# Softmax sums and shared gates inverted on ScalarE, as exp of minus the logarithm

**Profiler page.** How to read it: one execution, slowest core, us unless ns; L and a number is a source line. 1 busy time by engine, 2 the same in 40 slices (tenths; PEclk the granted TensorE clock), 3 DMA queues, 4 the chain that set the end, 5 groups by cost and what they waited for, 6 DMA issues and landing times. The chain is left out here.

```text
span 3573.7 us, 61644 instructions
## 1 busy us (share of the span) xinstructions
PE 3211.0 (90%) x20366; PEld 1661.6 (46%) x20366; DVE 2111.2 (59%) x5862; ACT 1218.6 (34%) x2823; POOL 1669.2 (47%) x924
## 2 busy tenths in 40 slices
PE   4567999999999999999999999999999998787997
PEld 2333434444444444444444444444444444355775
DVE  6853344466646664666466646664666467655655
ACT  3661333333333332333233323333333233311111
POOL 5740345355435553555355535553555356543332
PEclk8878999999999999999999999999999998878999
DMA  5872300112121101010101010101010100206996
GB/s 178 307 267 63 108 31 1 45 48 79 52 75 34 37 14 57 16 37 13 55 19 37 13 55 19 37 13 55 19 37 13 54 19 13 77 1 184 258 256 146
DMA packets 123825, 253.64 MB, mean 71 GB/s; under 512 B 38844, under 2 KB 41532, under 8 KB 121072
## 3 DMA queue, kind: packets, MB, share of 16 engines
q1 hardware_dynamic: 79168, 200.36, 16.8%
q0 software_dynamic: 44048, 49.26, 5.4%
q10 hardware_dynamic: 288, 0.00, 0.0%
HBM read 144.61 MB, written 202.16 MB: 97 GB/s over the span
## 5 line engine op out<-in xcount | busy, mean ns | idle before, releaser
L979 POOL TENSOR_TENSOR a_first_probs<-a_first_probs,a_probs 128x2048 f32<-128x2048 f32 (+2 forms) x256 | 950.3, 3712 | 936.8 <-ACT a_probs L1064 845.1
L1234 DVE CUSTOM_DVE_ANT_0 a_unused<-a_ps_ring,a_work 128x512 bf16<-128x512 f32 (+3 forms) x1536 | 779.1, 555 | 818.1 <-PE a_ps_ring L1574 814.0
L1064 ACT ACTIVATE a_probs<-a_ps_ring 128x512 f32<-128x512 f32 (+3 forms) x1280 | 508.4, 473 | 373.5 <-PE a_ps_ring L1608 266.8
L1598 PE MATMUL a_ps_ring<-a_k_t,a_q_t 32*128 32x512 f32 (+3 forms) x3072 | 434.1, 535 | 87.3 <-DVE a_row_max L1234 64.3
L1574 PE MATMUL a_ps_ring<-a_q_t,a_k_t 32*128 32x512 f32 (+3 forms) x3072 | 389.1, 545 | 14.5 <-DVE a_row_max L1234 12.5
L990 POOL DMA_INDIRECT d_slots<-a_rows,a_place_i x349 | 347.1, 994 | 78.8 <-issue 70.7
L986 POOL TENSOR_TENSOR a_attn_t<-a_attn_t,a_sum_inv 128x512 f32<-128x512 f32 x64 | 81.9, 1280 | 483.6 <-DVE a_sum_inv L1249 483.5
L1598 PEld LDWEIGHTS a_ps_ring<-a_k_t,a_q_t 32*128 32x128 f32 x3072 | 153.8, 184 | 288.2 <-issue 128.3
L1574 PEld LDWEIGHTS a_ps_ring<-a_q_t,a_k_t 32*128 32x128 f32 x3072 | 144.0, 188 | 281.8 <-issue 255.4
L1621 PE MATMUL a_ps_heads<-a_probs,a_values 128*32 128x512 f32 (+3 forms) x2560 | 265.6, 488 | 0.0
L1562 PE MATMUL a_ps_dense<-a_work,a_q_w 128*128 128x512 f32 x512 | 242.0, 616 | 16.4 <-PEq L142 7.5
(11 more groups left out here) (284 smaller groups left out, 4364.4 us busy)
## 6 DMA issues: line engine op xcount, KB each, us to landing
d_hidden<-e_hidden SPq DMA_DIRECT2D x7, 2048.0 KB, 8.2
d_normed_t<-e_normed_t SPq DMA_DIRECT2D x7, 2048.0 KB, 12.2
a_work<-d_normed_t SPq DMA_DIRECT2D x7, 2048.0 KB
a_hidden<-d_hidden SPq DMA_DIRECT2D x56, 256.0 KB, 2.8
out<-a_hidden SPq DMA_DIRECT2D x56, 256.0 KB
d_slots<-a_rows SPq DMA_DIRECT2D x32, 408.8 KB, 5.9
x_rows<-d_slots SPq DMA_DIRECT2D x32, 408.8 KB
x_w_gate<-w_gate SPq DMA_DIRECT2D x16, 512.0 KB
```

The lines of the kernel that those rows point to most:

```text
L979: nc.gpsimd.tensor_tensor(total_of, total_of, probs_of(m)[:, :, 0:width], ALU.add).then_inc(added, 1)
L1064: nc.scalar.activation(probs_of(m)[:, h, 0:width], score_bank(m, h)[:, 0:width], ACT.Exp).then_inc(exp_done, 1)
L1234: nc.vector.tensor_tensor_reduce(unused[:, (HG * k + h) % N_UNUSED, 0:width], row_bank(k, h)[:, 0:width], decay[:, at:at + width], 1.0, NE ...
L1598: nc.tensor.matmul(score_bank(m, h)[:, 0:width], q_t[st.g][dims, j * P:(j + 1) * P], k_t[st.g][dims, i0:i0 + width], start=True, stop=False)
```

**Starting point.**

- time, median of 3: 3526.29 us (3517.07 to 3528.06)
- profiled execution, span: 3573.7 us
- PE (TensorE) busy: 3211.0 us, 90%
- DVE (VectorE) busy: 2111.2 us, 59%
- POOL (GpSimd) busy: 1669.2 us, 47%
- ACT (ScalarE) busy: 1218.6 us, 34%
- DVE reciprocals of the sums, L1249: x256, 229.7 us, 928 ns each
- DVE reciprocals of the gates, L1395: x56 in the steps, median 1721 ns

**Task.**

```python
C = jax.nn.softmax(S, axis=-1)                 # 16 heads, S masked and with a decay by distance
attn = jnp.einsum('hij,hjd->hid', C, V)
h = h + attn @ o_w.T + o_b
...
si = jax.nn.silu(h @ sg.T) * (h @ su.T)        # the shared unit, on every token
si = jnp.clip(si, -10.0, 10.0)
shared = si @ sd.T
```

**Modification.** ScalarE reads the sums from PSUM with the function Ln, where it copied them before, and a second ScalarE instruction turns them into exp(-ln) in SBUF. For the shared gates, the instruction that added 1 to exp(-g) now takes Ln of it with bias 1, and one more takes exp of minus that. VectorE's reciprocals of both go, in the steps and in the tail. GpSimd waits for one signal for each half of the sums, not for four.

```diff
--- before.py
+++ after.py
@@ -539,14 +539,11 @@
 SOFT_SUM_AT = {True: (7, 1), False: (6, 1)}
 CHOOSE_AT = {True: (8, 1), False: (8, 1)}
 COUNT_AT = {True: (10, 0), False: (10, 0)}
-INVERT_GATE_AT = ((7, 1), (9, 1))
 GATE_AT = {True: ((7, 1), (10, 1)), False: ((7, 1), (10, 1))}
 RSTD_AT = {True: 3, False: 1}
 SOFT_PLUS_AT = {True: 6, False: 6}
 ROOT_AT = {True: 7, False: 8}
 LATE_SUMS_AT, LATE_MAXIMA_AT, EARLY_SUMS_AT, EARLY_MAXIMA_AT = (1, A), (2, A), (5, A), (5, B)
-PIECES = 4
-LATE_INVERT, EARLY_INVERT = (1, 1, 4, 4), (6, 8, 8, 9)
 LATE_MULTIPLY, EARLY_MULTIPLY = 5, 10
 PRODUCT_AT = {True: (7, 10), False: (9, 11)}
 N_PROLOGUE = 2 * N_PROJ + 1
@@ -982,7 +979,7 @@
 
                 heads = attn_t[:, g, half_cols(half)]
                 pool.wait_ge(heads_taken, 2 * s + half + 1)
-                pool.wait_ge(sums_inverted, PIECES * (2 * s + half + 1))
+                pool.wait_ge(sums_inverted, 2 * s + half + 1)
                 nc.gpsimd.tensor_tensor(heads, heads, sum_inv[half][:], ALU.mult).then_inc(heads_done, 1)
 
             def scatter_one(place_i, rows, k):
@@ -1080,7 +1077,9 @@
 
                 wait_from_1(act, heads_done, 2 * s + half - 1)
                 act.wait_ge(use.full, use.n + 1)
-                nc.scalar.activation(sum_inv[half][:], use.bank[:], ACT.Identity).then_inc(use.free, 1)
+                nc.scalar.activation(sum_inv[half][:], use.bank[:], ACT.Ln).then_inc(use.free, 1)
+                act.wait_ge(use.free, use.n + 1)
+                nc.scalar.activation(sum_inv[half][:], sum_inv[half][:], ACT.Exp, scale=-1.0).then_inc(sums_inverted, 1)
 
             def take_maxima(p, half, use):
 
@@ -1104,7 +1103,9 @@
                 nc.scalar.activation(inner_t[:, m, :], use.bank[:, 0:2 * P], ACT.Exp, scale=-1.0).then_inc(gate_e_made, 1)
                 nc.scalar.activation(gate_up, use.bank[:], ACT.Identity).then_inc(use.free, 1)
                 act.wait_ge(gate_e_made, MC * x + m + 1)
-                nc.scalar.activation(inner_t[:, m, :], inner_t[:, m, :], ACT.Identity, bias=1.0).then_inc(gate_e_done, 1)
+                nc.scalar.activation(inner_t[:, m, :], inner_t[:, m, :], ACT.Ln, bias=1.0).then_inc(gate_e_done, 1)
+                act.wait_ge(gate_e_done, MC * x + m + 1)
+                nc.scalar.activation(inner_t[:, m, :], inner_t[:, m, :], ACT.Exp, scale=-1.0).then_inc(gate_inverted, 1)
 
             def soft_parts(k, use):
 
@@ -1242,12 +1243,6 @@
                 cols = max_cols[:, tiles, :].rearrange("p i (h d) -> p i h d", d=HD)[:, :, :, 0]
                 nc.vector.tensor_tensor(cols, row_max[:, tiles, :, 0], row_max[:, tiles, :, 1], ALU.max).then_inc(max_done, 1)
 
-            def invert_sums(half, piece, use):
-
-                cols = slice(piece * HALF // PIECES, (piece + 1) * HALF // PIECES)
-                dve.wait_ge(use.free, use.n + 1)
-                nc.vector.reciprocal(sum_inv[half][:, cols], sum_inv[half][:, cols]).then_inc(sums_inverted, 1)
-
             def add_residual(t, i, use):
                 dve.wait_ge(residual_in[i % 2], 16 * (NT // 2 * t + i // 2 + 1))
                 dve.wait_ge(use.full, use.n + 1)
@@ -1388,11 +1383,6 @@
                         chain.done(nc.vector.tensor_tensor(counts_b[:], counts_b[:], k.chosen_b[:, j, :], ALU.add))
                         chain.wait()
                     dve.sem_inc(counts_summed, 1)
-
-            def invert_gate(x, m, inner_t):
-
-                dve.wait_ge(gate_e_done, MC * x + m + 1)
-                nc.vector.reciprocal(inner_t[:, m, :], inner_t[:, m, :]).then_inc(gate_inverted, 1)
 
             def gate(x, m, inner_t, gate_up, use, chain):
 
@@ -1430,16 +1420,12 @@
                     normalise(x, here, [rows[st.g % 2][:, j, 0:D] for j in range(2)], [tile[:] for tile in hidden], norm)
                 if (m, after) == SOFT_SUM_AT[first]:
                     soft_sum(x, here, dense(st.number("route", 0)), chain)
-                if (m, after) == INVERT_GATE_AT[0]:
-                    invert_gate(x, 0, inner_t)
                 if (m, after) == GATE_AT[first][0]:
                     gate(x, 0, inner_t, gate_up[0], dense(st.number("up", 0)), chain)
                 if (m, after) == CHOOSE_AT[first]:
                     choose(x, here, chain)
                 if (m, after) == COUNT_AT[first]:
                     count_chosen(here, chain)
-                if (m, after) == INVERT_GATE_AT[1]:
-                    invert_gate(x, 1, inner_t)
                 if (m, after) == GATE_AT[first][1]:
                     gate(x, 1, inner_t, gate_up[1], dense(st.number("up", 1)), chain)
 
@@ -1461,11 +1447,6 @@
                         row_maxima(st.s + 1, m)
                     if m in NARROW:
                         add_narrow(st, m)
-                    for piece in range(PIECES):
-                        if m == LATE_INVERT[piece] and not st.first:
-                            invert_sums(1, piece, dense(st.number("sums", 1)))
-                        if m == EARLY_INVERT[piece]:
-                            invert_sums(0, piece, dense(st.number("sums", 0)))
                     if st.t is not None:
                         tail_events(st, m, 1, norm, chain)
                     take_dense(st, m, C, chain)
@@ -1486,7 +1467,6 @@
                           [late_hidden[i] for i in tiles], chain)
 
             def late_gate(q, m, chain):
-                invert_gate(LATE_X + q, m, late_inner[q])
                 gate(LATE_X + q, m, late_inner[q], late_gate_up[q][m], late("up", m, q), chain)
 
             for n in range(N_PROJ, 2 * N_PROJ):
@@ -1497,12 +1477,8 @@
             chain = Chain(dve, late_step, 0)
             add_late(1, late("out", 1))
             add_late(0, late("out", 0))
-            invert_sums(1, 0, late("sums", 1))
-            invert_sums(1, 1, late("sums", 1))
             late_stats(1, chain)
-            invert_sums(1, 2, late("sums", 1))
             add_late(2, late("out", 2))
-            invert_sums(1, 3, late("sums", 1))
             late_stats(0, chain)
             add_late(3, late("out", 3))
             late_stats(3, chain)
```

**Outcome.** Change in run time: +0.38%.

| | before | changed |
|---|---|---|
| time, median (range) | 3528.06 us (3517.07 to 3536.23), 7 runs | 3543.11 us (3530.0 to 3546.9), 7 runs |
| ratio to before | | 1.0038, 95% interval 1.002 to 1.0056 |
| mean granted TensorE clock | 0.950 (median of 14 runs made with the experiments) | 0.954 |
| profiled execution, span | 3573.7 us; a second one 3529.2 us | 3538.4 us |

The forecast was 3510 us, and the range ended at 3538 us: both missed.

A forecast was written before the change was run, and what follows sets the result against it. The prediction took TensorE to bound the attention stage's steady steps, standing still only in short waits. From 3526 us it took 40 us, added 28 us and took 4 us for the tail: 3510 us, range 3478 to 3538 us.

The forecast's parts named there:

- VectorE's relief in the steady steps: Attention steps: without the reciprocals TensorE waits less for row maxima, some 1.5 us a step, about 40 us in all.
- 4 us in the tail: Last scatters wait 7.56 us for VectorE's places; VectorE sheds over 5 us ahead of them, 4 us counted back.
- ScalarE's second passes: Extra dependent ScalarE passes for sums and gates, seen by TensorE as 1.0 us a step, about 28 us over 28 steps.
- 0.6 us a step at the route: Route projection: the sums' second pass delays ScalarE's copy of the row shifts, and TensorE with it, by about 0.6 us.
- 0.2 us each at two row scores: Row scores: the gate's extra 0.42 us pass precedes their exponentials; half counted, twice a step, 0.4 us a step.
- 0.76 us of idle time: Route projection before the change: TensorE said to start it after 0.76 us idle, once ScalarE has copied the row shifts.
- VectorE's backlog: Tenth and eleventh groups of a step: VectorE, behind with sums and a gate, makes TensorE wait 1.50 us for row maxima.
- slower case: Routing work keeps row maxima late: 11 us back, passes cost 39 us, ending at 3550 us; slower by over 0.3%: chance 0.18.

**Why the prediction was wrong.**

It forecast 3510 us as a sum: 40 us back from VectorE's relief in the steady steps, 4 us in the tail, and 28 us lost to ScalarE's second passes. The kernel took 3543.1 us, 15 us more than before.

**The main cause: one exponential ahead of one copy.** ScalarE's second pass over the early half of the sums works in SBUF, but in ScalarE's order it stands ahead of the copy of the row shifts. That copy empties the one PSUM bank that TensorE's route projection needs. With the exponential moved behind the copy and everything else of the change kept, the kernel took 3508.2 us, 35 us less than the changed kernel and 19 us less than the kernel before (ratio 0.9949, interval 0.993 to 0.9967). The place of that one instruction, not the move to ScalarE, turned the gain into a loss.

**The cost was rightly placed and too small.** The prediction put 0.6 us a step at the route; the trace shows 0.58 us in most of 27 steps, 15.7 us in all. It put 0.2 us each at two row scores behind the gates' passes. These groups took 0.90 us in place of 0.71 us and 1.60 us in place of 1.36 us, but in only 18 of the 25 steps between 700 and 2900 us, and as before in the others. (It also took 0.76 us of idle time for a stop of TensorE at the route. That row was of the weight load; the matmuls had no gap there in that trace.)

What it left out is what can follow such a stop. Eight scores behind the route take 1.14 us at full clock. In 13 of the 27 steps with the stop they took longer, and in 7 of these over 1.5 us, up to 2.09 us at half clock; in a kernel that keeps VectorE's reciprocals and has the passes beside them it was 7 and 6 of 27. In a second trace of the unchanged kernel (3529.2 us; the one on the page before, of 3573.7 us, was unusually long), in a kernel with neither reciprocals nor passes, and in the one with the exponential moved it was none of 28 each.

How much of the 35 us that makes is open. By the median clocks (0.954, and 0.958 with the exponential moved) the time lost at half clock, an estimate, is 3543 x 0.046 = 163 us and 3508 x 0.042 = 147 us: 16 us, beside the 16 us of the stops. The kept traces show less of it: over the steady steps they are 29 us apart, of which 20 us are idle time of TensorE, and between 700 and 2900 us they have 92.2 and 81.9 us at half clock, of which half is lost, so 5 us. All passes together cost 41 us (3502.1 us without them, 3543.1 us with them), against the 28 us of the sum. The stops at the route and the slower scores account for 24 us of these; what makes the other 17 us was not taken apart.

**The gain was the step that failed most.** The prediction took VectorE's backlog, the work that it is behind with, for all that TensorE waits for before the last scores of a step, and gave back the whole 1.5 us in 27 steps, and 4 us in the tail. With the reciprocals gone and nothing put on ScalarE, the kernel took 3502.1 us: 25.6 us came back, tail included, not 44. TensorE's waits for row maxima between 700 and 3050 us shrank by only 13 us (51.1 to 38.0 us); the larger part is less time at half clock (122.9 to 78.5 us between 700 and 2900 us), which the prediction did not count at all. Three things held the rest.

First, the reciprocals partly ran in the shadow of GpSimd. GpSimd and VectorE in a step of the second trace of the unchanged kernel:

```profile
2289.47 4.51 POOL L979 TENSOR_TENSOR a_first_probs<-a_first_probs,a_probs 128x2048 f32<-128x2048 f32 x1 [1.84 <-ACT a_probs L1064]
2290.12 1.76 DVE L1249 RECIPROCAL a_sum_inv<-a_sum_inv 128x128 f32<-128x128 f32 x2
2291.80 0.49 DVE L1306 RECIPROCAL a_soft_w<-a_score 128x64 f32<-128x64 f32 x1
2292.33 1.74 DVE L1308 TENSOR_TENSOR a_soft_w<-a_soft_w,a_soft 128x64 f32<-128x64 f32 x1
```

and in the changed kernel:

```profile
2303.14 4.51 POOL L976 TENSOR_TENSOR a_first_probs<-a_first_probs,a_probs 128x2048 f32<-128x2048 f32 x1 [1.86 <-ACT a_probs L1061]
2303.80 0.55 DVE L1301 RECIPROCAL a_soft_w<-a_score 128x64 f32<-128x64 f32 x1
2304.38 3.36 DVE L1303 TENSOR_TENSOR a_soft_w<-a_soft_w,a_soft 128x64 f32<-128x64 f32 x1
```

The 128x64 multiply ends 0.09 us after GpSimd's add in both: 2294.07 after 2293.98 us, 2307.74 after 2307.65 us. It took 1.74 us, and 3.36 us once it could start earlier; where no add is under way it took 0.22 us. In each of the two kernels 20 of these multiplies met an add, and all ended 0.08 to 0.09 us after it. The multiply ends 4.60 us after the start of the add in both, so the 1.76 us of reciprocals that are gone gave nothing back here. The Trainium skill states in "SBUF — State Buffer", section "Who interferes with whom": an instruction of VectorE with two SBUF inputs contends with a GpSimd instruction that reads SBUF, and one with at most one SBUF input, outside the two-port modes, does not. The traces agree: the reciprocal of 128x64 took 0.49 us with an add under way and without one. That the shared port is the reason is argued from these times; no kernel without the adds was run.

Second, under the backlog lies a round trip. TensorE's wait before the last scores of a step, in the changed kernel:

```profile
2316.03 0.56 DVE L1235 CUSTOM_DVE_ANT_0 a_unused<-a_ps_ring,a_work 128x384 bf16<-128x384 f32 x1 [1.80 <-PE a_ps_ring L1550]
...
2317.13 0.38 PE L1574 MATMUL a_ps_ring<-a_k_t,a_q_t 32*128 32x128 f32 x2 [1.06 <-DVE a_row_max L1235]
```

VectorE had been idle for 1.80 us, waiting for the very scores whose maxima it must take before TensorE gets the bank back. So 1.06 us of the 1.5 us stays, and 1.06 us is also what the kernel with neither reciprocals nor passes shows in all 26 steps. In the second trace of the unchanged kernel only 19 of 26 steps had the 1.5 us; the other seven had 1.06 us already. What could come back at this place was 0.44 us, 19 times, or 8 us, about the 0.4 us a step that the prediction kept for its slower case. (The reciprocals ahead of it stand in the ninth and tenth groups, not the tenth and eleventh, and were three pieces of the sums and a gate.)

Third, relief and cost do not add up. Alone, the relief is worth 25.6 us; with the passes in place it is worth 2 us (3544.8 us with the passes beside the reciprocals, 3543.1 us with the passes in their stead). TensorE comes later to the place where VectorE was behind, so the same backlog costs it less: with the passes beside the reciprocals the wait was 1.06 us in 21 of 26 steps, and 1.64 us in five. That accounts for some 5 us (19 x 0.44 less 5 x 0.58). The rest goes with the clock: between 700 and 2900 us the relief alone took 44 us of half clock away (122.9 to 78.5 us), with the passes in place it added 10 us (81.9 to 92.2 us). Why is open.

**The tail's 4 us did not come.** From the last copy of sums to the first row load of the experts it took 118 us in the second trace of the unchanged kernel (3088.7 to 3206.4 us) and 119 us in the changed one (3096.2 to 3215.3 us). The 7.56 us for which GpSimd stood waiting in the first trace are not in the second, where the 48 late scatters run one after another. That term rested on one unusual execution.

**The slower case.** The prediction's strongest way to the other side, little relief and ScalarE's passes seen in full, came near in its time: 3543 us where it said 3550 us. That is in part luck. Its price for the passes, 39 us, was made of 0.6 us and twice 0.42 us a step; the stops and slower scores seen were 0.58 us and 0.43 us, and the measured 41 us has another 17 us in it. Its relief of 11 us and 4 us in the tail stands against 25.6 us and nothing in the tail. Its reason for the small relief was the routing work left on VectorE. What held that work up in the traces was the add of GpSimd, and under it lay a round trip that no relief of VectorE shortened.

**What to carry to other kernels.**

Before work is put on an engine that has time to spare, look at what that engine does next for the bounding one. An engine that is 34% busy still had one copy on the path in every step, and the new pass belongs behind it. Work taken off an engine gives back only what the next wait leaves: see when its next two-input operation could start beside a GpSimd add, and whether the bounding engine waits for a backlog or for a round trip. Count in how many steps a wait has the length that is priced. And take the rows of a forecast from an execution whose span fits the timed runs.

**What was not expected of the hardware.**

- A stop of 0.58 us in a stretch where TensorE was otherwise busy was followed by scores that ran partly or wholly at half clock in 13 of 27 steps of the changed kernel and 7 of 27 with the passes beside the reciprocals, and in none of 84 steps without the stop.
- The kernel before had the lowest mean clock of all (0.950) and still beat the changed one (0.954). In the steps of 700 to 2900 us it had 122.9 us at half clock, the changed one 92.2 us. There the half clock mostly fell on the shared unit's last projection, behind a stop of some 1 us in which TensorE waits for the places of the routed tokens. Of the 25 groups of four matmuls directly behind that stop, 23 took over 3 us (up to 3.78 us, where 1.98 us is the full-clock time). In the changed kernel it was 5 of 25, though the stop was longer (1.17 us against 0.98 us in most steps); with neither reciprocals nor passes 13, with the exponential moved 12, with the passes beside the reciprocals 9. Why is open.
- ScalarE's Ln out of PSUM took 0.597 us for 128x512, as long as the plain copy had. The Trainium skill says in "ScalarE: Activation LUTs", "Step-by-step: what each stage is for", that the throughput does not depend on the function; the trace agrees.
